# Batch 0's stacks filled in two halves of eight heads, with its loads and LayerNorm reordered

**Profile.** One profiled execution on the slowest core, in us unless ns is written; L12 is line 12 of the kernel. 1 busy time (PEld: TensorE's weight loads), 2 busy tenths in 40 slices (PEclk: granted clock), 3 DMA queues, 4 the chain that ended last, 5 costly groups with the idle time before them and its releaser, 6 DMA issues.

```text
span 1116.5 us, 16423 instructions
## 1 busy us (share of the span) xinstructions
PE 1042.3 (93%) x5610; PEld 443.7 (40%) x5610; DVE 854.8 (77%) x1188; ACT 763.5 (68%) x1470; POOL 603.6 (54%) x651
## 2 busy tenths in 40 slices
PE   5369999999999999999999999999999999999986
PEld 3134434444444444444444444444444443432333
DVE  5597677778778777877877788787878778788846
ACT  1147777777677777767777787777777677777661
POOL 2262354646576574647557564756756475653131
PEclk9599999999999999999999999999999999999998
DMA  4312143332424333232334333233433413143011
GB/s 121 126 52 63 30 128 65 107 95 68 104 57 129 78 114 88 84 92 64 118 78 122 85 91 94 62 108 76 131 81 91 112 51 104 50 134 88 21 48 38
DMA packets 95077, 96.24 MB, mean 86 GB/s; under 512 B 15250, under 2 KB 90898, under 8 KB 94994
## 3 DMA queue, kind: packets, MB, share of 16 engines
q1 hardware_dynamic: 91682, 92.31, 30.1%
q10 hardware_dynamic: 3312, 2.89, 0.9%
HBM read 27.00 MB, written 8.88 MB: 32 GB/s over the span
## 4 chain that ended last, share of the span: by engine, by line
PE 76%; DVE 11%; ACT 5%; issue 4%; DMA 2%; SPq 1%; POOL 1%; ACTq 0%; DVEq 0%; POOLq 0%
PE y_acc L1172 20%; PE scoresT L1139 18%; PE scores L1154 15%; PE shared L1123 12%; PE shared L1114 9%; DVE rowmax L850 5%; ACT probs L639 3%; DVE f_amax L914 1%; DVE f L833 1%; PE shared L1080 1%; SPq L328 1%; PE shared L1107 1%; ACT xqT L623 1%; DMA q_stack<-parts 1%; DVE y_recip L903 1%
## 5 line engine op out<-in xcount | busy, mean ns | idle before, releaser
L850 DVE TENSOR_REDUCE rowmax<-scores 128x2 f32<-128x1024 f32 x512 | 618.5, 1219 | 152.0 <-PE scores L1154 149.9
L639 ACT ACTIVATE probs<-scoresT 128x512 f32<-128x512 f32 x1024 | 598.2, 601 | 182.1 <-PE scoresT L1139 168.6
L1139 PE MATMUL scoresT<-q_stack,k_stack 98*128 98x512 bf16 x1024 | 387.5, 384 | 14.9 <-ACT probs L639 11.0
L1154 PE MATMUL scores<-k_stack,q_stack 96*128 96x512 bf16 x1024 | 308.8, 383 | 10.7 <-DVE rowmax L850 7.4
L1172 PE MATMUL y_acc<-probs,v_ones 128*17 128x512 f32 x2016 | 265.3, 598 | 0.2 <-ACT y_quad L665 0.2
L1139 PEld LDWEIGHTS scoresT<-q_stack,k_stack 98*128 98x128 bf16 x1024 | 98.3, 97 | 229.0 <-ACT probs L639 165.2
L1154 PEld LDWEIGHTS scores<-k_stack,q_stack 96*128 96x128 bf16 x1024 | 100.6, 99 | 109.1 <-DVE rowmax L850 12.8
L615 ACT ACTIVATE qk<-shared,bqk 128x256 f32<-128x256 f32 x120 | 57.1, 476 | 59.5 <-PE shared L1114 59.5
L484 POOL TENSOR_TENSOR parts<-qk,parts 128x1024 bf16<-128x1024 f32 x30 | 64.0, 2132 | 58.5 <-ACT parts L653 58.5
L514 POOL TENSOR_TENSOR f<-x,f 128x1024 f32<-128x1024 f32 x14 | 33.6, 2400 | 110.1 <-DVE f L833 110.1
L527 POOL TENSOR_TENSOR parts<-qk,sin_sb 128x512 f32<-128x512 f32 x30 | 38.4, 1280 | 97.0 <-ACT qk L615 97.0
(11 more groups left out here) (157 smaller groups left out, 947.3 us busy)
## 6 DMA issues: line engine op xcount, KB each, us to landing
q_stack<-parts SPq DMA_DIRECT2D x192, 128.0 KB
k_stack<-parts SPq DMA_DIRECT2D x186, 128.0 KB
xn<-in_L_attn_x_dram SPq DMA_DIRECT2D x16, 512.0 KB, 7.9
y_raw<-y_quad SPq DMA_DIRECT2D x120, 64.0 KB
yT<-recips SPq DMA_DIRECT2D x30, 256.0 KB
x<-in_L_attn_x_dram SPq DMA_DIRECT2D x15, 512.0 KB, 4.1
out_dram<-f SPq DMA_DIRECT2D x14, 512.0 KB, 5.1
q_stack<-maxparts SPq DMA_DIRECT2D x128, 4.0 KB, 1.7
```

What stands on the lines that cost most here:

```text
L639: nc.scalar.activation(probs[:, h % 8, kt, :], scoresT[kt % 2][:, :], ACT.Exp, scale=SCALE).then_inc(exp_done, 1)
L850: nc.vector.tensor_reduce(rowmax[:, g % 2, col:col + 2], scores[pair][:, :, :], AX.X, ALU.max).then_inc(rowmax_done, 1)
L1139: nc.tensor.matmul(scoresT[kt % 2][:, :], k_stack[:, b % 2, h, kt * P:(kt + 1) * P], q_stack[:, b % 2, h, :], start=True, stop=True).then_ ...
L1154: last = nc.tensor.matmul(scores[pair][:, u, :], q_stack[0:ROWS, b % 2, h, qt * P:(qt + 1) * P], k_stack[0:ROWS, b % 2, h, :], start=True, ...
```

**Starting point.**

- time, median of 3: 1117.61 us (1117.39 to 1122.47)
- profiled execution, its own time: 1118.32 us
- its span: 1116.5 us
- TensorE busy: 93%
- VectorE busy: 77%
- ScalarE busy: 68%
- GpSimd busy: 54%
- first row scores (L1154) start: 46.63 us

**Task.**

```python
q = _split_heads(x @ wq_w + wq_b)
k = _split_heads(x @ wk_w + wk_b)
v = _split_heads(x @ wv_w + wv_b)
q, k = _rope(q, k)
logits = jnp.einsum('bhqd,bhkd->bhqk', q, k) * HEAD_DIM ** (-0.5)
attn = jax.nn.softmax(logits, axis=-1)
y = jnp.einsum('bhqk,bhkd->bhqd', attn, v)
y = y.transpose(0, 2, 1, 3).reshape(B, T, D) @ wo_w + wo_b
# outer: x = x + attention(layernorm(x)); x = x + ffn(layernorm(x))
```

**Change tried.**

- For batch 0, the rows of Q and K are ordered by (half of the heads, dimension, head), so that partitions 0 to 63 hold heads 0 to 7. Weights, rotation tables and biases are loaded or permuted in that order first.
- Each stack copy of batch 0 becomes two of 64 KB; those for heads 0 to 7 are issued first. Row scores of head 0 wait for the first group, those of head 8 for the second.
- Tables and biases are loaded again in the old order, and the weights permuted again, for batches 1 to 15; GpSimd waits for the tables before its slots, ScalarE for the biases, TensorE for the weights.
- The first LayerNorm's small steps are spread over VectorE and GpSimd; Q's weights are permuted before it is applied, K's after.
- TensorE runs 84 matmuls on a constant before its first transposes.

```diff
@@ put_parts stays for batches 1 to 15; SyncE
+            def put_first_parts(which, part, a):
+                stack = (q_stack, k_stack)[which]
+                for g, pair in enumerate(GROUPS):
+                    if pair[which] != part:
+                        continue
+                    for half in range(2):
+                        sp.dma_start(stack[2 * g + half:ROWS:ROWS // HALF, 0, 8 * a:8 * a + 8, :],
+                                     parts[64 * a:64 * a + 64, which, part, half, :]).then_inc(first_stacks[a], 16)
             sp.wait_ge(first_rounded, 1)
-            put_parts(0, 0, 0)
+            put_first_parts(0, 0, 0)
             sp.wait_ge(first_rounded, 2)
-            put_parts(0, 0, 1)
+            put_first_parts(0, 1, 0)
             sp.wait_ge(first_rounded, 3)
-            put_parts(0, 1, 0)
+            put_first_parts(1, 0, 0)
             sp.wait_ge(first_rest_q, 2)
-            put_parts(0, 0, 2)
+            put_first_parts(0, 2, 0)
+            put_first_parts(0, 0, 1)
+            put_first_parts(0, 1, 1)
+            put_first_parts(1, 0, 1)
+            put_first_parts(0, 2, 1)
+            sp.wait_ge(first_rope_products, 2)
+            sp.dma_start(cos_sb[:, :], cos).then_inc(tables_again, 16)
+            sp.dma_start(sin_sb[:, :], sin).then_inc(tables_again, 16)
@@ GpSimd
-            scale_and_shift(0, ln1_stats, mv1, ln1, ln1_rstd)
+            pool.wait_ge(first_var, 1)
+            nc.gpsimd.tensor_tensor(ln1[:, 1, :], ln1[:, 0, :], neg_half[:, :], ALU.pow).then_inc(first_rstd, 1)
...
-            pool.wait_ge(rope_loaded, ROPE_LOADS)
+            pool.wait_ge(tables_again, 16 * 2)
             pool.wait_ge(bias_loaded, BIAS_LOADS)
@@ ScalarE
-                act.dma_start(w_raw[:, n], w.rearrange("(k p) n -> p k n", p=P)).then_inc(weights_loaded, 16)
-            act.dma_start(cos_sb[:, :], cos).then_inc(rope_loaded, 16)
-            act.dma_start(sin_sb[:, :], sin).then_inc(rope_loaded, 16)
+                act.dma_start(w_raw[:, n], w.rearrange("(k p) n -> p k n", p=P)).then_inc(weights_loaded[n], 16)
+            for table, source in ((cos_sb, cos), (sin_sb, sin)):
+                for a, rows in enumerate(source.rearrange("(d a h) t -> a d h t", a=2, h=8)):
+                    act.dma_start(table[64 * a:64 * a + 64, :], rows).then_inc(rope_loaded, 16)
...
-            put_first_k(1)
+            put_first_k(1, 0)
             act.wait_ge(first_rest_k, 2)
-            put_first_k(2)
+            put_first_k(2, 0)
+            put_first_k(1, 1)
+            put_first_k(2, 1)
+            act.wait_ge(biases_again, 16 * 4)
@@ VectorE
+            nc.vector.tensor_scalar(ln1[:, 0, :], mv1[:, :, 1], EPS, 1.0, ALU.add, ALU.mult).then_inc(first_var, 1)
...
+            permute(0, wq_sb)
+            dve.wait_ge(first_rstd, 1)
+            nc.vector.scalar_tensor_tensor(out=ln1[:, 3, :], in0=mv1[:, :, 0], scalar=-1.0, in1=ln1[:, 1, :],
+                                           op0=ALU.mult, op1=ALU.mult).then_inc(first_shift, 1)
+            dve.wait_ge(first_shift, 1)
             for n in range(TT):
                 nc.vector.tensor_scalar(xn[:, n, :], xn[:, n, :], ln1[:, 1, n:n + 1], ln1[:, 3, n:n + 1],
                                         ALU.mult, ALU.add).then_inc(first_ln, 1)
+            permute(1, wk_sb)
...
+            permute_again()
@@ TensorE
+            for _ in range(WARM_UPS):
+                last = nc.tensor.matmul(shared[:, 0:P], ident16[:, :], ident16[:, :], start=True, stop=True)
...
-            pe.wait_ge(wperm_made, 1)
             pe.wait_ge(first_xnT_act, 1)
             for which, w in enumerate((wq_sb, wk_sb)):
+                pe.wait_ge(wperm_made, which + 1)
...
+            pe.wait_ge(wperm_again, 1)
...
-                if h == 0 and pair == 0:
+                if b == 0 and h % 8 == 0 and pair == 0:
+                    pe.wait_ge(first_stacks[h // 8], PER_STACKS)
+                elif h == 0 and pair == 0:
-                    wait(pe, stack_loaded, PER_STACKS * (b + 1))
+                    wait(pe, stack_loaded, PER_STACKS * b)
```

More of the change, by code:

```diff
@@ L70 @@
 CONSTS = 5
-ROPE_LOADS, BIAS_LOADS = 16 * 6, 16 * 5
+ROPE_LOADS, BIAS_LOADS = 16 * 12, 16 * 5
+WARM_UPS = 84
 PER_STACKS = 16 * 4 * len(GROUPS)
@@ L139, in build @@
         bqk = sb("bqk", [P, 2, 2])
+        first_bqk = sb("first_bqk", [P, 2, 2])
         bv_all = sb("bv_all", [P, D])
@@ L222, in build @@
         ones16 = probs[:, 2, 1, 0:P].bitcast(BF16)
-        weights_loaded = sem("weights_loaded")
+        weights_loaded = [sem(f"weights_loaded{n}") for n in range(2)]
         rhs_loaded = sem("rhs_loaded")
@@ L228, in build @@
         first_x = [sem(f"first_x{n}") for n in range(TT)]
+        first_var = sem("first_var")
+        first_rstd = sem("first_rstd")
+        first_shift = sem("first_shift")
         first_ln = sem("first_ln")
@@ L256, in build @@
         stack_loaded = sem("stack_loaded")
+        first_stacks = [sem(f"first_stacks{a}") for a in range(2)]
+        tables_again = sem("tables_again")
+        biases_again = sem("biases_again")
+        wperm_again = sem("wperm_again")
         scores_full = sem("scores_full")
@@ L444, in _, with scale_and_shift, normalise @@
             pool.wait_ge(consts_made, CONSTS)
-            def scale_and_shift(b, stats, mv, ln, steps):
+            def scale_and_shift(b, stats, mv, ln, steps, skipped):
                 wait(pool, stats, b + 1)
                 nc.gpsimd.tensor_scalar(ln[:, 0, :], mv[:, :, 1], EPS, 1.0, ALU.add, ALU.mult).then_inc(steps, 1)
-                wait(pool, steps, 4 * b + 1)
+                wait(pool, steps, 4 * (b - skipped) + 1)
                 nc.gpsimd.tensor_tensor(ln[:, 1, :], ln[:, 0, :], neg_half[:, :], ALU.pow).then_inc(steps, 1)
-                wait(pool, steps, 4 * b + 2)
+                wait(pool, steps, 4 * (b - skipped) + 2)
                 nc.gpsimd.tensor_tensor(ln[:, 2, :], mv[:, :, 0], ln[:, 1, :], ALU.mult).then_inc(steps, 1)
-                wait(pool, steps, 4 * b + 3)
+                wait(pool, steps, 4 * (b - skipped) + 3)
                 nc.gpsimd.tensor_scalar(ln[:, 3, :], ln[:, 2, :], -1.0, 1.0, ALU.mult, ALU.mult).then_inc(steps, 1)
-            def normalise(b, stats, mv, ln, steps, source, target, done):
-                scale_and_shift(b, stats, mv, ln, steps)
-                wait(pool, steps, 4 * b + 4)
+            def normalise(b, stats, mv, ln, steps, source, target, done, skipped):
+                scale_and_shift(b, stats, mv, ln, steps, skipped)
+                wait(pool, steps, 4 * (b - skipped) + 4)
                 for n in range(TT):
@@ L485, in slot @@
                 if s == 16 * LAST - 5:
-                    pool.wait_ge(stack_loaded, PER_STACKS * B)
+                    pool.wait_ge(stack_loaded, PER_STACKS * (B - 1))
                     nc.gpsimd.memset(wo_lanes, 0.0).then_inc(lanes_zeroed, 1)
@@ L489, in slot @@
                 if b is not None:
-                    normalise(b, ln2_stats, mv2, ln2, ln2_rstd, residual(b), ffn_rows(b), ln2_done)
+                    normalise(b, ln2_stats, mv2, ln2, ln2_rstd, residual(b), ffn_rows(b), ln2_done, 0)
                 b = batch_after_first(s, LN1_APPLY)
                 if b is not None:
-                    normalise(b, ln1_stats, mv1, ln1, ln1_rstd, xn, xn, ln1_done)
+                    normalise(b, ln1_stats, mv1, ln1, ln1_rstd, xn, xn, ln1_done, 1)
                 b = batch_at(s, QUANT_ROUND)
@@ L520, in slot @@
                     wait(pool, shared_free, filled(name, 1, b))
-                    wait(pool, stack_loaded, PER_STACKS * b)
+                    if b == 1:
+                        for a in range(2):
+                            pool.wait_ge(first_stacks[a], PER_STACKS)
+                    wait(pool, stack_loaded, PER_STACKS * (b - 1))
                     first, second = qk[:, 0, which, :], qk[:, 1, which, :]
@@ L557, in _ @@
                     for half in range(2):
-                        act.dma_start(bqk[:, half, n:n + 1],
-                                      bias.rearrange("(h s d) -> s d h", s=2, d=HALF)[half]).then_inc(rope_loaded, 16)
+                        for a in range(2):
+                            act.dma_start(first_bqk[64 * a:64 * a + 64, half, n:n + 1],
+                                          bias.rearrange("(a h s d) -> s a d h", a=2, s=2, d=HALF)[half, a]).then_inc(rope_loaded, 16)
             act.dma_start(wv_sb[:, :, :], wv.rearrange("(k p) n -> p k n", p=P)).then_inc(bias_loaded, 16)
@@ L572, in _ @@
             act.dma_start(bo_all[:, :], bo.partition_broadcast(P)).then_inc(bias_loaded, 16)
+            with nc.allow_non_contiguous_dma(reason="biases of 256 numbers, once"):
+                for n, bias in enumerate((bq, bk)):
+                    for half in range(2):
+                        act.dma_start(bqk[:, half, n:n + 1],
+                                      bias.rearrange("(h s d) -> s d h", s=2, d=HALF)[half]).then_inc(biases_again, 16)
```

(28 more changed lines are left out.)

**After the run.** The edit cost 1.3% of the run time.

| | before | changed |
|---|---|---|
| median | 1117.8 us (4 runs) | 1132.35 us (4 runs, 1130.6 to 1134.32) |
| ratio | 1 | 1.0128, 95% interval 1.0113 to 1.0144 |
| profiled execution, its own time | 1118.32 us | 1130.6 us |
| its span | 1116.5 us | 1128.5 us |
| first row scores start | 46.63 us | 57.86 us |

The changed kernel is 14.5 us slower by the medians. The profiled execution is the quickest of the four and shows 12.0 us of that in its span; 11.2 us of them are there when the first row scores start.

A forecast was written before the change was run, and what follows sets the result against it. The start was taken to bound the kernel: row scores, held by late tables (near 45.5 us) plus 7.2 us, start near 52.8 us despite a 5 us shorter front, so 1117.6 + 6.2 = 1124 us, range 1115 to 1129 us.

The forecast's parts named there:

- That the row scores would wait for batch 1's transposes and not for their stacks: First row scores: TensorE's order puts batch 1's transposes ahead, which wait for GpSimd's LayerNorm; stacks full by about 36 us.
- The front, sized at 5 us: Before batch 0's stack copies: Q's first part ready near 19 us instead of 24.2 us, about 5 us earlier.
- 2.5 us for LayerNorm, permutation and transposes: In the front: shorter LayerNorm steps give about 1.5 us, split permutation and warm transposes about 1 us.
- The warm-up matmuls: First projection on TensorE: 6.46 us should fall to the second's 3.60 us, giving back 2.9 us.
- The issues: 36 half copies at the price of a whole one, 0.61 us: SyncE, ahead of the tables: 36 issues at 0.61 us from about 20 us end at 42 us; halving bytes saves almost nothing.
- shared issue work of 2 or 3 us: SyncE's issues alongside ScalarE's twelve half copies: sharing may add 2 or 3 us.
- From tables to row scores: Batch 1's LayerNorm on GpSimd through both transpose groups: 7.2 us, after tables land near 45.5 us.
- the forecast start, 52.8 us: First row scores on TensorE: start near 52.8 us, 6.2 us later than before.
- That the end moves by as much as the start: Slots after the first row scores follow in fixed order, so the 6.2 us adds whole: 1117.6 + 6.2 = 1124 us.
- The strongest way to end not slower: SyncE's issues: 64 KB costs about 0.4 us, tables land near 38 us, row scores begin near 45 us, kernel 1116 us.

**Why the prediction failed, and what it had right.**

The forecast was 1124 us, slower by 6.2 us; the kernel took 1132.35 us, slower by 14.5 us. The direction and the mechanism were right, the size was less than half of what came, and the range, up to 1129 us, did not hold it. What failed is the sum: the shorter front was sized 2.5 us too large, the time to issue the half copies 2.7 us too small, and the end moved some 3 us more than the start.

**The main cause.** GpSimd waits, ahead of all its slots, for tables that batch 1's rotation alone needs, and SyncE issues these tables behind 36 copies. Batch 1's LayerNorm stands on GpSimd behind that wait, TensorE's transposes behind the LayerNorm, and batch 0's first row scores behind the transposes. In the changed kernel the statistics were ready at 34.7 us, the tables at 50.8 us, and the row scores began at 57.86 instead of 46.63 us. With that wait alone moved to the rotation, all issues left as they were, the kernel took 1114.03 us: 18.3 us less than the changed kernel and 3.8 us less than the one before (ratio 0.9961). With the tables issued early and the wait left in place it took 1114.48 us. With the reload and its wait alone added to the kernel before it took 1126.71 us, 8.9 us more than before. So the shortened front and the half copies together gain 3.8 us, and one wait set too early turns the whole into a loss.

**That the row scores would wait for batch 1's transposes and not for their stacks.** Right. They did not wait for their stacks at all, and what the first eight heads' stacks had gained stood idle behind batch 1's chain.

**The front, sized at 5 us, gave 2.85 us.** This was the first term that was mis-sized: Q's first part was expected near 19 us and was ready at 21.36 us, and the first copy was issued at 22.52 instead of about 20 us. The first transposes began at 12.45 us and took 1.94 us in the kernel before, and began at 10.18 us and took 1.41 us in the changed one:

```profile
12.45 1.94 PE L1050 MATMUL scoresT<-ident,xn 128*128 128x128 f32 x8 [12.45 <-DVE xn L739]
...
10.18 1.41 PE L1115 MATMUL scoresT<-ident,xn 128*128 128x128 f32 x8 [0.87 <-DVE xn L799]
```

Together these gave 2.8 us, where the forecast had 2.5 us for LayerNorm, permutation and transposes. Two other things took what was missing.

- The warm-up matmuls were expected to make the first projection as quick as the second and so to give back 2.9 us. It took 5.40 us, the second 3.60 us, and before it had taken 6.46 us: 1.1 us. Not even this is shown to come from the warm-ups, because a kernel without them, the kernel before with only the reload and its wait added, had 5.26 us in its trace. In the trace of the changed kernel the granted clock fell to half (1.2 GHz) from about 13.7 to 17.2 us, just as the projection ran. The warm-ups had ended at 9.3 us; between them and the projection TensorE had 1.41 us of transposes and waited 1.57 us for the copy. The windows of the changed kernel show the fall (clock 0.87, then 0.79):

```profile
10.00:15.00 5.00, 3.25 (x11) 1.73 (x12) 2.41 (x9) 1.96 (x3) 0.00 (x0) 0.87 0.49 120
15.00:20.00 5.00, 5.00 (x10) 2.04 (x9) 2.82 (x4) 0.00 (x0) 0.00 (x0) 0.79 0.80 202
```

  The same view gives the clock of the kernel before as 1.00 up to 30 us, although most matmuls of its first projection took 0.86 us each. What this kernel's clock was before its first fall is read from the durations:

```profile
15.00:20.00 5.00, 5.00 (x6) 2.10 (x7) 1.31 (x3) 0.00 (x0) 0.00 (x0) 1.00 0.79 236
```

  The Trainium skill, "TensorE: Matmul & The Clock Gate" (Part 1: The HAM clock gate), says that the gate knows two levels, 1.2 and 2.4 GHz, and that activity is what releases it; both agree with this trace, where the projections' matmuls cost 0.86 us at the lower level and 0.43 us at the upper, and where 13 warm-up matmuls started per us up to 7 us and 20 per us after it.
- ScalarE loads, right behind the raw weights, the tables in halves and eight small pieces of the biases: twelve issues where it had six. The chain of waits of the changed kernel runs through these issues:

```profile
7.58 0.60 ACTq L591
...
11.13 0.81 ACT L597
```

  Its function table load began at 11.13 us instead of 7.36 us, and its copy of the turned rows at 12.53 us, 0.9 us after the last transpose. TensorE waited 1.57 us for that copy, 0.55 us before; with the shortened front but the old loads it waited 0.57 us. The forecast put these added issues at nothing; the wait grew by 1.0 us.

**The issues: 36 half copies at the price of a whole one, 0.61 us.** Right as a price, too low as a sum. This was the second term that was mis-sized. The view of SyncE's copies gives a median of 609 ns in the changed kernel, for 64 KB, and 610 ns before, for 128 KB:

```profile
L348 SPq DMA_DIRECT2D q_stack<-parts x24: 593/609/998, 22.5 to 46.6; - x24
```

But 36 of them ran from 22.52 to 47.23 us, 24.7 us where 22 were forecast. About 1.5 us of the 2.7 us is the step from one issue to the next, 0.65 us instead of 0.61 us in the 24 issues outside the slow stretch. The other 1.3 us came in the twelve issues from 33.03 us, which took 9.05 us, 0.75 us each, while ScalarE issued its own twelve (9.26 us from 30.35 us). The forecast had named shared issue work of 2 or 3 us, but left it out of its sum; what fell together with ScalarE's issues was 1.3 us.

**From tables to row scores.** Right: 7.2 us forecast, 7.0 us measured (50.84 to 57.86 us). The late front (2.5 us) and the longer time to issue the copies (2.7 us) make up the 5.1 us between the forecast start, 52.8 us, and the measured one.

**That the end moves by as much as the start.** Too low by some 3 us. The start moved by 11.2 us and the late slots by 10.7 us, as assumed. Another 1.4 us came in the last slots of the profiled execution, where the granted clock fell once. The other three executions had spans 2 to 4 us longer still (1130.5, 1130.5 and 1132.5 us) at a slightly lower mean clock (0.970, 0.971 and 0.968 against 0.973). Of these there is no trace, so where their time went, and why, stays open. Such a late fall of the clock is not the change's own: a kernel with the shortened front alone, without half copies and reload, had one too (0.66 from 1070 to 1080 us).

**The strongest way to end not slower** was that a 64 KB issue costs 0.4 us, for 1116 us. It fell with the 0.609 us measured. Such an early end is reached by the wait's place instead: 1114.03 us.

**What to carry to other kernels.**

A wait that guards a reload belongs directly ahead of the first instruction that reads the reloaded data. Set at a convenient place, ahead of a loop, it guards everything behind it in that engine's program, and another engine's order can carry it back to work that looks unrelated: here one moved line was worth 18.3 us. Before a stage's input is made earlier, list everything that stands ahead of the stage in its engine's order and ask when each item is released; and when a copy is cut in two, count the issues, not the bytes.

**What the runs showed of the hardware.**

- An issue on SyncE costs the same for 64 KB (609 ns) as for 128 KB (610 ns), and on ScalarE 712 ns for 64 KB (687 to 982 ns). Loads of 0.2 KB took 0.6 us or more each. Still, batch 0's 36 half copies took SyncE 24.7 us and its 18 whole ones 15.2 us in the kernel before, less than twice as much, as the last eight whole ones took 1.05 us each, most of them while ScalarE issued copies too:

```profile
25.37 6.64 SPq L328 DMA_DIRECT2D q_stack<-parts  x10
...
32.06 5.92 SPq L328 DMA_DIRECT2D k_stack<-parts  x6
...
38.03 2.51 SPq L328 DMA_DIRECT2D q_stack<-parts  x2
```
- While stack copies run, the DMA share stays near a half: 0.54 at 180 GB/s with whole copies, 0.44 to 0.57 at 137 to 163 GB/s with half copies. The load of weights and inputs reached 0.80 at 202 GB/s. The Trainium skill, "DMA: Bandwidth & Descriptors" (Why a DMA increments its semaphore by 16 and not by 1), says that such a copy is split over the largest number of DMA engines, up to 16, that divides the slowest dimension on both sides. Each stack copy writes 8 partitions, whole or half, which by that rule is 8 engines of 16. The measured shares lie near that half; no run here changed that dimension.
- A burst of matmuls on TensorE did not keep the clock up until the work came. In the experiment with the front alone the same happened: warm-ups from 2.26 us on for 6.59 us, transposes of 1.40 us from 11.00 us, and then the first projection at 5.29 us, the second at 3.60 us. In four traces with warm-ups the first projection took 5.19 to 5.40 us, in two without them 5.26 and 6.46 us, and the transposes ahead of it 1.40 or 1.41 us against 1.94 us. A kernel without warm-ups but with the rest of the front was not run, so beyond the 0.5 us of the transposes no gain of theirs is shown.
